# Last pass of a gated linear attention block: two of eight tiles of z transposed on TensorE, engine orders and ternary loads rearranged

## The chip, the core and the metric

One core of a Trainium2 chip runs the whole kernel as one program. The metric is the device time of one execution in microseconds (us); the number for a kernel is the median of its runs. The profile is one execution of the same program, with its own time.

## What is computed

A block of three parts on x of shape (4, 256, 512), 1024 tokens by 512 features, each with a residual:

```python
x = x + 0.5 * ffn(layernorm(x), w_gate, w_up, w_down)      # ternary weights, 1376 inner features
x = x + attention(layernorm(x), Wq, Wk, Wv, Wo, Wg, Win, ...)
x = x + 0.5 * ffn(layernorm(x), w_gate, w_up, w_down)

# attention: 32 query heads, 8 key/value heads, 128 wide, chunks of 128 tokens
q, k = rope(x @ Wq.T), rope(x @ Wk.T)
scores = q_chunk @ k_chunk.T * decay            # causal, within a batch of 256 tokens
y = scores @ (v * dt)  (+ the state of the chunk before, folded into the scores here)
y = y / rms(y) * gnorm_w
z = y * silu(x @ Wg.T)
out = z.reshape(tokens, 32 * 128) @ Wo.T
```

## The kernel before

The tokens lie as eight tiles of 128 on the partitions. The attention runs in eight passes, one for each key/value head with its four query heads. Every matmul of an f32 value is done in three matmuls of rounded f32 parts (hi x hi, lo x hi, hi x lo; `three_pass`, L1361), so a product of 128 x 512 with four steps of 128 is twelve matmuls.

Each pass has steps named by a letter and a number. On TensorE: R0 to R9 project keys and queries, G0 to G7 are the gate products of the tiles, S0 to S11 scores, Y0 to Y7 the products with v, O0 to O7 the products of z with Wo. G and O share two PSUM banks in turn (`mul_free`), and the one of two steps ago must have been read out. On VectorE: C, A, L make the rotated q and k and their lower parts, P multiplies scores by decay, G finishes silu, Y makes z of a tile (L1326), Z the block transpose (L1334), T the lower part of the transposed z (L1341), X adds O's result to x (L1349). On ScalarE: R, K the copies of q and k, E the decay, G tanh, Y the squares, T the upper part of the transposed z (L1278). On GpSimd: R, M the masks of the decay, Y the reciprocal root, W a split of weights.

The product O wants z with features on the partitions. VectorE transposes z in 32x32 blocks (Z), SyncE writes the 256 KB to DRAM (L1175) and loads them back in four DMAs with the blocks in their new places (L1180, its step T), into z's own buffer. ScalarE then multiplies by gnorm into z_t_hi, and VectorE makes z_t_lo, one instruction for each of four heads. Two slots alternate, so Z of a tile waits until the product O of two tiles ago is done (`slot_free`). Each engine does its steps in a list that is written out by hand: `PROLOGUE`, `ORDER` for seven passes, `LAST` for the last one (L941 to L989). Nothing is reordered on the chip; a step that waits holds up all behind it on its engine.

The last pass also prepares the second feed-forward network: B (statistics of x) and N (normalize) on VectorE with N on GpSimd for the root, N on TensorE (four transposes of 128x128 into a bank of t or d, L162), N on ScalarE and D on VectorE for the upper and lower part; and F on TensorE, four early gate products of eight f16 matmuls (F0 and F1 into the banks of y, F2 and F3 into those of the scores). SyncE's F loads the ternary weights of this network from DRAM, 1408 KB each (L1171): F0 gate, F1 up, F2 down. The up products of the network wait until all eight tiles of x are added to.

Of the kernel before, what the change touches and what calls it, by code (L numbers as in the profile page):

```python
# [21 lines left out]
P = 128  # L22
B, L, HID = 4, 256, 512
H, KVH, D = 32, 8, 128
REP = H // KVH
FF = 1376
TOK = B * L
NT = TOK // P
# [911 lines left out]
def steps(text):  # L940
# [33 lines left out]
}  # L974
LAST = {
    "tensor": steps(
        "S1 G2 S2 Y0 S3 R7 Y1 S4 G3 R8 S5 Y2 R9 G4 Y3 O0 S6 S7 O1 Y4 S8 G5 S9 S10 Y5 O2 S11 Y6 O3 N0 G6 Y7 N1 "
        "N2 G7 N3 O4 O5 F0 F1 F2 O6 O7 F3"),
    "scalar": steps(
        "G4 K8 Y3 K9 E6 E7 E8 E9 T2 Y4 E10 G5 Y5 T3 E11 Y6 T4 G6 N0 N1 N2 Y7 T5 G7 N3 T6 T7"),  # L980
    "vector": steps(
        "A6 P4 C7 Y1 L6 Z1 A7 G3 C8 L7 A8 T0 P5 C9 Y2 G4 A9 T1 L8 L9 Z2 X0 B0 P6 Y3 P7 P8 Z3 T2 X1 P9 P10 Y4 "
        "G5 Z4 T3 X2 B1 P11 N0 Y5 B2 Z5 N1 X3 N2 B3 T4 D0 D1 N3 G6 Y6 T5 G7 Y7 D2 D3 Z6 X4 X5 Z7 T6 T7 X6 X7"),
    "gpsimd": steps(
        "W3 Y0 M3 Y1 R7 R8 Y2 R9 M4 Y3 N0 M5 M6 M7 Y4 Y5 N1 N2 N3 Y6 Y7"),
    "sync": steps(
        "R1 Z0 T0 Z1 R2 T1 R3 F0 Z2 T2 Z3 T3 Z4 T4 F1 Z5 T5 F2 Z6 T6 Z7 T7"),
}
NR = 2 + 2 * REP  # L989
SQ = 32  # L990
NZ = 2
NSQ = P // SQ
# [41 lines left out]
def attention(ctx, nc, banks, place, x, ident, x_hi, x_lo, stats, ins, v_dram, g_dram, z_dram, handover, v_stored, q, ternary,  # L1034
# [46 lines left out]
    y_ready, square_done, eps_done, rinv_done = (sig(n, NT) for n in ("y_ready", "square_done", "eps_done",  # L1081
                                                                     "rinv_done"))
    z_done, blocks_done, zhi_done, zlo_done = (sig(n, NT) for n in ("z_done", "blocks_done", "zhi_done", "zlo_done"))
    z_written, z_read = ([sem(f"{w}{n}") for n in range(NZ)] for w in ("z_written", "z_read"))

    def until(eng, sg, g, k):
# [134 lines left out]
    def scalar(act):  # L1221
        head.hi_done.start(act)
        act.wait_ge(table_loaded, 32)
        for what, n, g in passes("scalar"):
            if what == "W":
                if n == 1 and g == 0:
                    act.wait_ge(handover.v_ready, NV)
                split_hi(act, n, g)
            elif what == "R":

                until(act, rot_ready, g, n + 1)
                until(act, rot_done, g, n - 1)
                act.activation(rot_b[0:64, n % 2, :], rot_bank[n % 2][64:128, :], ACT.Copy)
                act.activation(rot_b[64:128, n % 2, :], rot_bank[n % 2][0:64, :],  # L1234
                               ACT.Copy).then_inc(swap_done.sem, 1)
            elif what == "K":
                until(act, rot_done, g, n + 1)
                if n == 0:
                    until(act, score_ready, g, 0)
                elif n == 2 + REP + 1:  # L1240
                    until(act, score_ready, g, 3 * B // 2)
                act.activation(rotated(0, n), rot_a[:, n % 2, :], ACT.Copy).then_inc(qk_hi_done.sem, 1)
            elif what == "E":
                b, m = n // 3, n % 3
                if n == 0 and g == 0:
                    act.wait_ge(handover.dt_step, DT_STEPS)
                if m == 0:

                    until(act, y_ready, g, 2 * b - 2)
                    until(act, mask_done, g, 2 * b + 1)  # L1250
                elif m == 2:
                    until(act, mask_done, g, 2 * b + 2)
                for h in range(REP):
                    if m == 0:
                        rows, bias = g_rows[:, b % 2, h, 0:P], dt(g, NT + 2 * b, h)
                    elif m == 1:
                        rows, bias = g_rows[:, b % 2, h, P:L], dt(g, 2 * NT + b, h)
                    else:
                        rows, bias = g_masked[:, h, :], dt(g, NT + 2 * b + 1, h)
                    last = act.activation(prob[:, b % 2, m, h, :], rows, ACT.Exp, bias=bias)  # L1260
                last.then_inc(decay_done.sem, 1)
            elif what == "G":
                m = mul_at("G", g, n)
                act.wait_ge(mul_ready.sem, m + 1)
                until(act, zlo_done, g, n - 3)
                act.activation(z[:, n % 4, :, :].rearrange("p h e -> p (h e)"), mul_bank[m % 2][:, :], ACT.Tanh,
                               scale=0.5).then_inc(tanh_done.sem, 1)
            elif what == "Y":
                until(act, y_ready, g, n + 1)
                until(act, square_done, g, n)  # L1270
                for h in range(REP):
                    last = act.activation(junk[:, h, :], y_bank[n % 2][:, h * D:(h + 1) * D], ACT.Square,  # L1272
                                          scale=(4.0 / D) ** 0.5, accum_out=sumsq[:, n, h:h + 1])
                last.then_inc(square_done.sem, 1)
            elif what == "T":
                slot, use = z_slot(g, n)
                act.wait_ge(z_read[slot], 16 * NSQ * use)
                act.activation(by_head(z_hi[:, slot, :, :]), landed(n), ACT.Copy,  # L1278
                               scale=gnorm[:, 0:1]).then_inc(zhi_done.sem, 1)
            elif what == "N":  # L1280
                until(act, y_ready, g, NT)
                head.hi(act, n, n)

    def vector(dve):
        head.start_vector(dve)
        dve.wait_ge(table_loaded, 32)
        for what, n, g in passes("vector"):
# [27 lines left out]
            elif what == "G":  # L1315
                m = mul_at("G", g, n)
                zt = z[:, n % 4, :, :].rearrange("p h e -> p (h e)")
                until(dve, tanh_done, g, n + 1)
                dve.scalar_tensor_tensor(out=zt, in0=zt, scalar=1.0, in1=mul_bank[m % 2][:, :],
                                         op0=ALU.add, op1=ALU.mult).then_inc(silu_done.sem, 1)  # L1320
            elif what == "Y":
                until(dve, rinv_done, g, n + 1)
                until(dve, silu_done, g, n + 1)
                for h in range(REP):
                    zt = z[:, n % 4, h, :]
                    last = dve.scalar_tensor_tensor(out=zt, in0=y_bank[n % 2][:, h * D:(h + 1) * D],  # L1326
                                                    scalar=rinv[:, n, h:h + 1], in1=zt,
                                                    op0=ALU.mult, op1=ALU.mult)
                last.then_inc(z_done.sem, 1)
            elif what == "Z":  # L1330
                slot, _ = z_slot(g, n)
                until(dve, z_done, g, n + 1)
                slot_free(dve, g, n)
                dve.transpose(out=z_blocks[slot].rearrange("p (j h a) -> p j h a", j=NSQ, h=REP),  # L1334
                              in_=z[:, n % 4, :, :].rearrange("p h (j c) -> p j h c", j=NSQ)).then_inc(blocks_done.sem, 1)
            elif what == "T":
                slot, _ = z_slot(g, n)
                until(dve, zhi_done, g, n + 1)
                for h in range(REP):
                    head_columns = lambda part: part[:, slot, h, :].rearrange("p (i a) -> p i a", i=NSQ)  # L1340
                    last = dve.scalar_tensor_tensor(out=head_columns(z_lo), in0=landed(n)[:, h, :, :],  # L1341
                                                    scalar=gnorm[:, 0:1], in1=head_columns(z_hi).bitcast(F32),
                                                    op0=ALU.mult, op1=ALU.subtract)
                last.then_inc(zlo_done.sem, 1)
            elif what == "X":
                m = mul_at("O", g, n)
                dve.wait_ge(mul_ready.sem, m + 1)
                until(dve, x_added, g - 1, n + 1)
                dve.tensor_tensor(x[:, n, :], mul_bank[m % 2][:, :], x[:, n, :], ALU.add).then_inc(x_added.sem, 1)  # L1349
            elif what == "B":  # L1350
                until(dve, x_added, g, n + 1)
                head.stats(dve, n)
            elif what == "N":
                head.normalize(dve, n, n, 0)
            elif what == "D":
                until(dve, y_ready, g, NT)
                head.lo(dve, n, n)

    def tensor(pe):
# [17 lines left out]
        for what, n, g in passes("tensor"):  # L1377
# [56 lines left out]
            elif what == "N":  # L1434
                if n == 0:
                    until(pe, cos_done, g, NR)
                head.transpose(pe, n, n, 0)
            elif what == "F":
                pe.wait_ge(q_loaded[0], 16)
                if n < 2:  # L1440
                    until(pe, z_done, g, NT - 1 + n)
                ffn.early_gate(pe, n)
# [112 lines left out]
```

## Time and profile before

| | |
|---|---|
| median of three runs | 1040.98 us (1040.5, 1040.98, 1043.75) |
| the profiled execution | 1040.52 us, of which the span of the trace is 1038.6 |
| TensorE busy | 1024.6 us, 99% of the span |
| VectorE, ScalarE, GpSimd busy | 66%, 54%, 42% |
| chain that ended last | PE 92%, DVE 3%, DMA 3%, issue 1%, SPq 1% |
| mean granted TensorE clock | 0.998 |

Starts are in microseconds from the span's start. A line "L1365" is a line of the kernel. A step of TensorE appears as twelve, three, eight, sixteen or four matmuls; their lengths overlap (0.39 us each with a new one every 0.23). A bracket at the end of a timeline's row gives the idle time of the engine before this instruction and what released it.

### The profile page before, as it was taken

To read this page: it belongs to the slowest core of one execution; us is meant where nothing else is said; L and a number is where in the kernel's file an instruction comes from. 1 tells how busy PE (TensorE), PEld (TensorE's weight loads), DVE (VectorE), ACT (ScalarE), POOL (GpSimd) and SP (SyncE) were. 2 spreads that over 40 slices of the span, in tenths; PEclk is the share of its full clock that TensorE was granted. 3 is DMA by queue.
4 is the path that set the end of the run, shared out by engine and by line. 5 is a ranking of instruction groups with operands and counts; after the bars stand their busy time and mean duration, and the time that the engine had idled before them with its cause. 6 is when DMAs were issued, how large, how long until landed. Compare 5 with 4: busy or idle time off the path is not lost.

```text
span 1038.6 us, 16033 instructions
## 1 busy us (share of the span) xinstructions
PE 1024.6 (99%) x5042; PEld 777.4 (75%) x5042; DVE 690.1 (66%) x1579; ACT 561.2 (54%) x1476; POOL 437.4 (42%) x399
## 2 busy tenths in 40 slices
PE   8999999999999999999999999999999999999998
PEld 6444568888888888888888888888888888754444
DVE  6864632478868786876878678687778878844111
ACT  6644124575756656665665666566576656414310
POOL 1444100464544635454453655544455455214320
PEclk9999999999999999999999999999999999999999
DMA  9311043425424342442424244152423414510001
GB/s 375 166 69 66 1 152 89 150 44 170 116 68 152 102 136 70 151 132 51 163 91 143 61 153 142 42 175 84 139 88 126 142 49 149 172 42 1 0 21 61
DMA packets 82891, 111.76 MB, mean 108 GB/s; under 512 B 7265, under 2 KB 65377, under 8 KB 78721
## 3 DMA queue, kind: packets, MB, share of 16 engines
q1 hardware_dynamic: 82816, 110.85, 33.3%
q8 instruction: 37, 0.61, 0.2%
q14 instruction: 38, 0.30, 0.1%
HBM read 83.30 MB, written 27.53 MB: 107 GB/s over the span
## 4 chain that ended last, share of the span: by engine, by line
PE 92%; DVE 3%; DMA 3%; issue 1%; SPq 1%; ACT 0%; DVEq 0%; ACTq 0%
PE bank_u L1365 32%; PE bank_t L1365 20%; PE bank_g L1421 8%; PE bank_d L553 7%; PE bank_u L348 7%; PE bank_d L1365 6%; PE bank_g L348 5%; PE bank_g L856 4%; PE bank_d L348 1%; DMA raw<-in_w_gate 1%; DMA z_by_blocks<-z_blocks 1%; DMA z<-z_by_blocks 1%; DVE z_t_lo L1341 1%; PE bank_t L162 1%; PE bank_u L875 0%
## 5 line engine op out<-in xcount | busy, mean ns | idle before, releaser
L1200 POOL TENSOR_TENSOR rot_sin<-rot_sin,rotary_and_mask 128x512 f32<-128x512 f32 x80 | 110.5, 1381 | 123.4 <-ACT rot_sin L1234 123.4
L1311 DVE SCALAR_TENSOR_TENSOR prob<-bank_d,stats,prob 128x128 f32<-128x128 f32 x384 | 107.5, 343 | 37.3 <-PE bank_d L1365 23.8
L1365 PE MATMUL bank_u<-wo_hi,z_t_hi 128*128 128x512 f32 x256 | 101.8, 398 | 4.3 <-DVE z_t_lo L1341 3.0
L1341 DVE SCALAR_TENSOR_TENSOR z_t_lo<-z,gnorm,z_t_hi 128x128 fp32r<-128x128 f32 x256 | 92.4, 422 | 17.0 <-ACT z_t_hi L1278 16.9
L1365 PE MATMUL bank_u<-wg_hi,ax_hi 128*128 128x512 f32 x256 | 101.6, 397 | 0.0
L1365 PE MATMUL bank_t<-ax_hi,wq_hi 128*128 128x512 f32 x256 | 100.4, 392 | 0.2 <-DVE rot_cos L1295 0.2
L1365 PE MATMUL bank_u<-wo_lo,z_t_hi 128*128 128x512 f32 x256 | 100.4, 392 | 0.0
L1365 PE MATMUL bank_u<-wo_hi,z_t_lo 128*128 128x512 f32 x256 | 100.2, 392 | 0.0
L1365 PE MATMUL bank_u<-wg_lo,ax_hi 128*128 128x512 f32 x256 | 99.7, 390 | 0.0
L1365 PE MATMUL bank_u<-wg_hi,ax_lo 128*128 128x512 f32 x256 | 99.7, 389 | 0.0
L1365 PE MATMUL bank_t<-ax_lo,wq_hi 128*128 128x512 f32 x256 | 99.6, 389 | 0.0
L1365 PE MATMUL bank_t<-ax_hi,wq_lo 128*128 128x512 f32 x256 | 99.6, 389 | 0.0
L1421 PEld LDWEIGHTS bank_g<-v,prob 128*128 128x128 f32 x768 | 95.5, 191 | 5.0
L1421 PE MATMUL bank_g<-v,prob 128*128 128x128 f32 x768 | 95.9, 274 | 0.0
L509 POOL TENSOR_TENSOR inner_lo_ffn<-prod_ffn,inner_hi_ffn 128x512 f16<-128x512 f32 (+1 forms) x44 | 53.6, 1218 | 87.7 <-ACT inner_hi_ffn L417 87.7
L1278 ACT ACTIVATE z_t_hi<-z,gnorm 128x512 fp32r<-128x512 f32 x64 | 46.2, 721 | 72.1 <-DMA z<-z_by_blocks 71.8
L1215 POOL TENSOR_TENSOR sum_eps<-sumsq,eps 128x4 f32<-128x4 f32 x64 | 21.1, 330 | 149.7 <-ACT squares L1272 149.7
L1260 ACT ACTIVATE prob<-g_rows,stats 128x128 f32<-128x128 f32 x256 | 80.0, 393 | 0.6 <-POOL g_rows L1212 0.2
L463 DVE TENSOR_TENSOR prod_ffn<-bank_u,gate_ffn 128x512 f32<-128x512 f32 x44 | 30.4, 691 | 72.9 <-PE bank_u L348 63.9
L1326 DVE SCALAR_TENSOR_TENSOR z<-bank_g,rinv,z 128x128 f32<-128x128 f32 x256 | 71.7, 342 | 7.6 <-POOL rinv L1217 6.5
L1295 DVE TENSOR_TENSOR rot_cos<-bank_t,rotary_and_mask 128x512 f32<-128x512 f32 x80 | 54.8, 685 | 30.0 <-ACT rot_sin L1234 30.0
L1272 ACT ACTIVATE squares<-bank_g 128x128 f16<-128x128 f32 x256 | 66.7, 275 | 14.9 <-PE bank_g L1421 14.8
(161 smaller groups left out, 2475.7 us busy)
## 6 DMA issues: line engine op xcount, KB each, us to landing
g_rows<-g_rows_dram SPq DMA_DIRECT2D x32, 512.0 KB, 5.9
z_by_blocks<-z_blocks SPq DMA_DIRECT2D x64, 256.0 KB, 2.2
z<-z_by_blocks SPq DMA_DIRECT2D x256, 64.0 KB, 2.1
raw_qo<-in_w_q SPq DMA_DIRECT2D x8, 1024.0 KB, 7.0
raw_g<-in_w_g SPq DMA_DIRECT2D x8, 1024.0 KB, 5.1
raw_qo<-in_w_o SPq DMA_DIRECT2D x8, 1024.0 KB, 5.1
ternary<-q SPq DMA_DIRECT2D x3, 1408.0 KB, 4.8
q<-ternary SPq DMA_DIRECT2D x3, 1408.0 KB, 6.9
```

What stands on the lines that cost most here:

```text
L348: last = pe.matmul(bank[:, cols], self.q[m][:, k, ds(i * P, P)], xs[:, k, s * HALF + cols.start:s * HALF + cols.stop], start=k + part == 0 ...
L509: pool.tensor_tensor(self.inner_lo[part].rearrange("p a n -> p (a n)"), self.prod[:, slot, :], self.inner_hi[part].rearrange("p a n -> p ( ...
L553: last = pe.matmul(self.down_bank[slot][:, cols], inner[:, f, ds(t * P, P)], self.q[2][:, f, cols], start=f + part == 0, stop=f == FT - 1 ...
L1200: pool.tensor_tensor(rot_b[:, n % 2, :], rot_b[:, n % 2, :], sin, ALU.mult).then_inc(sin_done.sem, 1)
L1260: last = act.activation(prob[:, b % 2, m, h, :], rows, ACT.Exp, bias=bias)
L1272: last = act.activation(junk[:, h, :], y_bank[n % 2][:, h * D:(h + 1) * D], ACT.Square, scale=(4.0 / D) ** 0.5, accum_out=sumsq[:, n, h:h ...
L1295: dve.tensor_tensor(rot_a[:, n % 2, :], rot_bank[n % 2][:, :], cos, ALU.mult).then_inc(cos_done.sem, 1)
L1311: last = dve.scalar_tensor_tensor(out=p, in0=s_bank[n % 2][:, h * P:(h + 1) * P], scalar=dt(g, 2 * b + kc, h), in1=p, op0=ALU.mult, op1=AL ...
L1326: last = dve.scalar_tensor_tensor(out=zt, in0=y_bank[n % 2][:, h * D:(h + 1) * D], scalar=rinv[:, n, h:h + 1], in1=zt, op0=ALU.mult, op1=A ...
L1341: last = dve.scalar_tensor_tensor(out=head_columns(z_lo), in0=landed(n)[:, h, :, :], scalar=gnorm[:, 0:1], in1=head_columns(z_hi).bitcast( ...
L1365: last = pe.matmul(out, a(k)[i], b(k)[j], start=k == k_range[0] and n == 0, stop=k == k_range[-1] and n == 2)
L1421: last = pe.matmul(y_bank[n % 2][:, h * D:(h + 1) * D], prob[:, b % 2, m, h, :], v[:, 2 * b + kc, :], start=m == mine[0][0], stop=m == min ...
```

## The change

It touches the last pass alone. The step H6, H7 of TensorE transposes z of tiles 6 and 7, four times 128x128 each, into the banks of t; ScalarE's and VectorE's T of these two tiles read that bank, with one instruction on VectorE in place of four. Z and T of these tiles are gone from VectorE's and SyncE's lists. The lists of all five engines are given anew. SyncE loads the ternary weights F0 behind T2 (it was ahead of Z2), F1 between Z4 and T4 (behind T4 before) and F2 behind T5, as before; R2 is ahead of Z0 (it was behind Z1).

```diff
@@ -974,19 +974,20 @@
 }
 LAST = {
     "tensor": steps(
-        "S1 G2 S2 Y0 S3 R7 Y1 S4 G3 R8 S5 Y2 R9 G4 Y3 O0 S6 S7 O1 Y4 S8 G5 S9 S10 Y5 O2 S11 Y6 O3 N0 G6 Y7 N1 "
-        "N2 G7 N3 O4 O5 F0 F1 F2 O6 O7 F3"),
+        "S1 G2 S2 Y0 S3 R7 Y1 S4 G3 R8 S5 Y2 R9 Y3 O0 G4 S6 S7 O1 S8 Y4 G5 O2 S9 S10 Y5 Y6 S11 G6 O3 N0 Y7 N1 G7 "
+        "O4 N2 H6 O5 N3 O6 H7 F0 F1 F2 O7 F3"),
     "scalar": steps(
-        "G4 K8 Y3 K9 E6 E7 E8 E9 T2 Y4 E10 G5 Y5 T3 E11 Y6 T4 G6 N0 N1 N2 Y7 T5 G7 N3 T6 T7"),
+        "K8 K9 E6 Y3 E7 G4 E8 T2 Y4 E9 G5 E10 T3 Y5 E11 Y6 G6 T4 N0 Y7 N1 G7 T5 N2 T6 N3 T7"),
     "vector": steps(
-        "A6 P4 C7 Y1 L6 Z1 A7 G3 C8 L7 A8 T0 P5 C9 Y2 G4 A9 T1 L8 L9 Z2 X0 B0 P6 Y3 P7 P8 Z3 T2 X1 P9 P10 Y4 "
-        "G5 Z4 T3 X2 B1 P11 N0 Y5 B2 Z5 N1 X3 N2 B3 T4 D0 D1 N3 G6 Y6 T5 G7 Y7 D2 D3 Z6 X4 X5 Z7 T6 T7 X6 X7"),
+        "A6 C7 P4 Y1 G3 L6 A7 Z1 P5 T0 L7 C8 C9 Y2 A8 A9 Z2 L8 L9 X0 T1 P6 P7 G4 Y3 Z3 T2 X1 P8 Y4 B0 Z4 P9 G5 T3 "
+        "P10 X2 B1 P11 N0 Y5 Z5 G6 N1 B2 T4 X3 Y6 N2 G7 D0 T5 B3 D1 X4 N3 T6 D2 Y7 D3 T7 X5 X6 X7"),
     "gpsimd": steps(
-        "W3 Y0 M3 Y1 R7 R8 Y2 R9 M4 Y3 N0 M5 M6 M7 Y4 Y5 N1 N2 N3 Y6 Y7"),
+        "W3 Y0 M3 Y1 R7 M4 R8 Y2 R9 Y3 M5 Y4 M6 M7 N0 Y5 N1 Y6 N2 Y7 N3"),
     "sync": steps(
-        "R1 Z0 T0 Z1 R2 T1 R3 F0 Z2 T2 Z3 T3 Z4 T4 F1 Z5 T5 F2 Z6 T6 Z7 T7"),
+        "R1 R2 Z0 T0 Z1 T1 R3 Z2 T2 F0 Z3 T3 Z4 F1 T4 Z5 T5 F2"),
 }
 NR = 2 + 2 * REP
+TURNED = NT - 2
 SQ = 32
 NZ = 2
 NSQ = P // SQ
@@ -1081,6 +1082,7 @@
     y_ready, square_done, eps_done, rinv_done = (sig(n, NT) for n in ("y_ready", "square_done", "eps_done",
                                                                      "rinv_done"))
     z_done, blocks_done, zhi_done, zlo_done = (sig(n, NT) for n in ("z_done", "blocks_done", "zhi_done", "zlo_done"))
+    z_turned = sem("z_turned")
     z_written, z_read = ([sem(f"{w}{n}") for n in range(NZ)] for w in ("z_written", "z_read"))
 
     def until(eng, sg, g, k):
@@ -1272,6 +1274,12 @@
                     last = act.activation(junk[:, h, :], y_bank[n % 2][:, h * D:(h + 1) * D], ACT.Square,
                                           scale=(4.0 / D) ** 0.5, accum_out=sumsq[:, n, h:h + 1])
                 last.then_inc(square_done.sem, 1)
+            elif what == "T" and g == KVH - 1 and n >= TURNED:
+                slot, _ = z_slot(g, n)
+                act.wait_ge(z_turned, n - TURNED + 1)
+                slot_free(act, g, n)
+                act.activation(z_hi[:, slot, :, :].rearrange("p h t -> p (h t)"), rot_bank[n % 2][:, :], ACT.Copy,
+                               scale=gnorm[:, 0:1]).then_inc(zhi_done.sem, 1)
             elif what == "T":
                 slot, use = z_slot(g, n)
                 act.wait_ge(z_read[slot], 16 * NSQ * use)
@@ -1333,6 +1341,13 @@
                 slot_free(dve, g, n)
                 dve.transpose(out=z_blocks[slot].rearrange("p (j h a) -> p j h a", j=NSQ, h=REP),
                               in_=z[:, n % 4, :, :].rearrange("p h (j c) -> p j h c", j=NSQ)).then_inc(blocks_done.sem, 1)
+            elif what == "T" and g == KVH - 1 and n >= TURNED:
+                slot, _ = z_slot(g, n)
+                until(dve, zhi_done, g, n + 1)
+                dve.scalar_tensor_tensor(out=z_lo[:, slot, :, :].rearrange("p h t -> p (h t)"), in0=rot_bank[n % 2][:, :],
+                                         scalar=gnorm[:, 0:1],
+                                         in1=z_hi[:, slot, :, :].rearrange("p h t -> p (h t)").bitcast(F32),
+                                         op0=ALU.mult, op1=ALU.subtract).then_inc(zlo_done.sem, 1)
             elif what == "T":
                 slot, _ = z_slot(g, n)
                 until(dve, zhi_done, g, n + 1)
@@ -1435,6 +1450,12 @@
                 if n == 0:
                     until(pe, cos_done, g, NR)
                 head.transpose(pe, n, n, 0)
+            elif what == "H":
+                until(pe, z_done, g, n + 1)
+                pe.wait_ge(head.lo_done.sem, head.lo_done.now(0, n - TURNED + 1))
+                for h in range(REP):
+                    last = pe.transpose(rot_bank[n % 2][:, h * P:(h + 1) * P], z[:, n % 4, h, :], ident[:, :])
+                last.then_inc(z_turned, 1)
             elif what == "F":
                 pe.wait_ge(q_loaded[0], 16)
                 if n < 2:
```

## Rows read from the trace of the kernel before

**Rows 1.** Windows, two passes: PE, PEld, DVE, ACT, POOL busy, clock, DMA share, GB/s.
```profile
780.00:862.00 82.00, 82.00 (x406) 69.43 (x406) 63.64 (x155) 50.45 (x146) 39.88 (x34) 1.00 0.29 100
862.00:942.00 80.00, 75.12 (x373) 54.10 (x372) 53.54 (x140) 33.71 (x107) 24.14 (x34) 0.98 0.35 114
```

**Rows 2.** Timeline of TensorE, last pass: start, length, instruction [idle time before, releaser].
```profile
863.65 0.48 PE L1365 MATMUL bank_t<-ax_hi,wq_hi 128*128 128x512 f32 x1
...
874.92 0.50 PE L1365 MATMUL bank_d<-q_hi,k_hi 128*128 128x512 f32 x1 [1.05 <-DVE q_lo L1303]
...
891.48 0.47 PE L1365 MATMUL bank_u<-wo_hi,z_t_hi 128*128 128x512 f32 x1 [0.42 <-DVE z_t_lo L1341]
...
907.60 0.50 PE L1365 MATMUL bank_u<-wo_hi,z_t_hi 128*128 128x512 f32 x1 [1.23 <-DVE z L1319]
...
918.02 0.47 PE L1365 MATMUL bank_u<-wo_hi,z_t_hi 128*128 128x512 f32 x1 [2.17 <-DVE z_t_lo L1341]
...
919.91 0.63 PE L1365 MATMUL bank_u<-wo_lo,z_t_hi 128*128 128x512 f32 x1
...
925.15 0.39 PE L348 MATMUL bank_d<-xT_hi_ffn,q 128*128 128x512 f16 x1
```

**Rows 3.** Chain of work that ended last: start, length, what.
```profile
865.32 4.74 DMA z<-z_by_blocks
...
876.58 2.72 PE bank_u L1365 x12
...
884.97 1.78 PE bank_g L1421 x16
...
896.72 5.02 DMA z_by_blocks<-z_blocks
```

**Rows 4.** Timeline of VectorE, last pass.
```profile
864.24 1.23 DVE L1303 TENSOR_TENSOR q_lo<-rot_cos,q_hi 128x512 fp32r<-128x512 f32 x1
...
889.60 0.71 DVE L1334 STREAM_TRANSPOSE z_blocks<-z 128x512 f32<-128x512 f32 x1 [1.48 <-PE bank_u L1365]
890.23 1.10 DVE L1341 SCALAR_TENSOR_TENSOR z_t_lo<-z,gnorm,z_t_hi 128x128 fp32r<-128x128 f32 x4
891.25 0.68 DVE L1349 TENSOR_TENSOR x<-bank_u,x 128x512 f32<-128x512 f32 x1
...
902.30 0.68 DVE L1319 SCALAR_TENSOR_TENSOR z<-z,bank_u 128x512 f32<-128x512 f32 x1
...
916.74 1.14 DVE L1341 SCALAR_TENSOR_TENSOR z_t_lo<-z,gnorm,z_t_hi 128x128 fp32r<-128x128 f32 x4 [4.36 <-ACT z_t_hi L1278]
```

**Rows 5.** The page's list of DMA issues: writes of z, KB each, us to landing.
```profile
z_by_blocks<-z_blocks SPq DMA_DIRECT2D x64, 256.0 KB, 2.2
```

**Rows 6.** Timeline of SyncE's DMA issues, last pass.
```profile
894.20 0.37 SPq L1171 DMA_DIRECT2D q<-ternary  x1
896.72 0.34 SPq L1175 DMA_DIRECT2D z_by_blocks<-z_blocks  x1
...
912.64 1.75 SPq L1180 DMA_DIRECT2D z<-z_by_blocks  x4
```

**Rows 7.** Timeline of ScalarE, last pass.
```profile
879.20 1.28 ACT L1260 ACTIVATE prob<-g_masked,stats 128x128 f32<-128x128 f32 x4 [3.52 <-POOL g_masked L1212]
...
915.98 0.72 ACT L1278 ACTIVATE z_t_hi<-z,gnorm 128x512 fp32r<-128x512 f32 x1 [9.24 <-DMA z<-z_by_blocks]
```

**Rows 8.** Timeline of TensorE around three of the norm's transposes.
```profile
899.38 0.60 PE L162 MATMUL bank_t<-ident,xn_ffn 128*128 128x128 f32 x4
899.82 0.60 PE L162 MATMUL bank_d<-ident,xn_ffn 128*128 128x128 f32 x4
900.17 0.48 PE L1365 MATMUL bank_u<-wg_hi,ax_hi 128*128 128x512 f32 x1
...
903.00 0.60 PE L162 MATMUL bank_d<-ident,xn_ffn 128*128 128x128 f32 x4
```

**Rows 9.** The loads of tile q, 860 to 925 us.
```profile
DMA to landing us min/median/max: 6.1/6.9/9.5
```

## Prediction

> **What bounds the kernel now.** The page was read first: TensorE is busy for 99% of the span and is 92% of the chain that ended last (the table above), so a change helps only by what TensorE does in less time, or no longer waits for. The windows by pass show where that can be [rows 1]. In the seventh pass TensorE is busy in 82.00 of 82 us: it has no hole. From 862 to 942 us it is busy in 75.12 of 80, and this is the one stretch below full clock (0.98). After 942 comes only the second feed-forward network, which the change doesn't touch.
>
> The timeline of TensorE then gives the holes one by one [rows 2]: 1.05 us ahead of scores S6 (they wait for VectorE's q_lo), 0.42 ahead of O3, 1.23 ahead of O5, 2.17 ahead of O6. They are 4.87 together. The last matmul before a hole is drained (0.39 us long, where the next normally starts 0.23 after it: a product of twelve takes 2.72 [rows 3]), so each hole costs about 0.16 more, 0.64 for four. In the second half of the 2.17 us wait nothing is left to run: early gates F0 to F2 are used up, and O6 and O7 follow, in which matmuls last 0.63 in place of 0.39 [rows 2], the lower of the clock's two levels, 1.2 in place of 2.4 GHz. From O6's start (918.02) to F3's (925.15) are 7.13 us; two products are 5.44, so the lower clock costs 1.69. **The sum of what can be won is 4.87 + 0.64 + 1.69 = 7.20 us.** From R9's start at 863.65 to F3's at 925.15 TensorE takes 61.5 us.
>
> Why O6 is late is read from VectorE, ScalarE and SyncE. A tile of z that goes through DRAM takes a block transpose (the next instruction starts 0.63 later [rows 4]), a write of 2.2 (median [rows 5]), then four loads: issued at 912.64, they let ScalarE go on at 915.98, 3.34 later, after 9.24 idle [rows 6, 7]; ScalarE's copy is 0.72, VectorE's remainder 1.14 [rows 4, 7]. From z to its product that is 0.6 + 2.2 + 3.3 + 0.7 + 1.1 = 7.9 us.
>
> **The change, part by part.**
> 1. *z of tiles 6 and 7 by TensorE.* Added on TensorE: eight transposes of 128x128 f32 with the same operands as the norm's. Four of those step 0.44 and 0.35 us (899.38 to 899.82 to 900.17) [rows 8], so H6 and H7 cost 0.8 to 0.9 together; 0.88 is taken. The trace gives 0.60 for the four as a modelled length, which as an upper end makes 1.2. Removed on VectorE: two block transposes (2 x 0.63), and T as one instruction of 128x512 from PSUM, near the silu product's 0.68 (902.30 [rows 4]), in place of four taking 1.14: 1.26 + 0.9 = 2.2 us of VectorE less. ScalarE's T reads a bank and not the landed tile: 0.6 to 0.72, the same. SyncE loses 2 writes and 8 loads. From z to product the way is now 0.4 (H) + 0.7 + 0.7 and three handovers of about 0.12: 2.2 us in place of 7.9. H waits for the norm's D0 and D1, since it takes their banks; behind it on TensorE stand O5 and F0.
> The page "TensorE: Matmul & The Clock Gate" of the Trainium skill, Part 4, gives about 275 ns for a PE transpose in a kernel. The rows here show four of them in 0.35 to 0.44, one start every 0.1 us. Laid end to end by the page's figure the eight would be an estimated 2.2 us, and the time 1.3 us above the one from the rows.
>
> 2. *TensorE's order.* Same products, only interleaved otherwise: nothing on its own. With product 2.72, scores 0.68 (a quarter of a product), y 1.70 or 0.85 [rows 3] and transposes 0.4, and no wait, the starts are: R9 863.65, Y3 866.4, O0 868.1, G4 870.8, S6 873.5, O1 874.9, S8 877.6, G5 879.1, O2 881.8, S9 884.5, Y5 885.9, Y6 887.6, G6 889.1, O3 891.8, N0 894.5, Y7 894.9, N1 896.6, G7 897.0, O4 899.7, N2 902.4, H6 902.8, O5 903.2, N3 905.9, O6 906.3, H7 909.0, F0 909.4, O7 914.6, F3 917.3. That is 7.8 earlier than now; 1 us of it is no wait: from G6 to O5 products now take up to 2.83 (G7, 900.17 to 903.00 [rows 8]), which I expect to stay.
>
> 3. *VectorE's order.* Replayed with steps of 0.62 for 128x512 and 1.04 for four of 128x128 (889.60, 890.23, 891.25 [rows 4]): P5, which now stands behind Z1, ends at 864.1, ahead of Y3 (866.4). Z2 waits for O0 (871.0), then L8, L9 end at 872.9, ahead of S6 (873.5): the 1.05 hole goes, because G4 stands before S6 and the silu product and X0 don't stand before L9. T1 ends at 874.6, ahead of O1 by 0.2. X1 at 880.7 (O2 881.8), P9 886.4 (Y6 887.6), X2 889.8 (O3 891.8), Y5 893.2 (Y7 894.9). Z4 waits 1.0 for O2 and Z5 1.5 for O3 (until 894.7). From there VectorE has sixteen steps without a pause: Z5 G6 N1 B2 T4 X3 Y6 N2 G7 D0 T5 B3 D1 X4 N3 T6, 11 us, and reaches N1 at 896.4 (TensorE 896.6), X3 899.0 (899.7), D0 901.7 (H6 902.8), T5 902.8 (O5 903.2), N3 905.3 (905.9), T6 905.9 (906.3). Slack is 0.2 to 1 us all along. **Here VectorE is late next**: what it loses beyond 0.2 to 0.4, TensorE waits for. Lower end 0, upper end 3 us (three or four steps at the 1.23 that one q_lo took, 0.6 more than the others [rows 4], and one late load of a microsecond). I take 0.3.
>
> 4. *ScalarE and GpSimd.* ScalarE waited 3.52 us at E8 for GpSimd's M5 [rows 7], which stood behind N0; now it stands ahead of N0, and the wait shrinks. It is worth nothing by itself: even at today's 879.20 + 1.28 E8 ends at 880.5, and P8, which uses it, comes at 880.7. GpSimd's N1 to N3 move behind Y5 to Y7, each a step of some 1 us in ScalarE's shadow: N1's input is ready at 890.6, its use is at 896.0.
>
> 5. *Ternary loads.* F0 moves behind T2, F1 ahead of T4, F2 stays behind T5. Behind T2's loads F0 could at most slow them to the 4.74 that a load once took with others in flight [rows 3], 1.4 over 3.34: T2 would be there at 878.5, VectorE asks at 879.0. A write issued 2.5 us behind F1 (896.72 after 894.20 [rows 6]) landed after 5.02 [rows 3], 7.5 after F1's issue. So Z3's write (issued 879.0, F0 at 875.5) lands near 883 to 884 and T3 near 886.4 to 887.3; VectorE asks at 887.0, and its product starts only at 891.8. F1 at 885.8 stands ahead of T4's loads, which SyncE issues when Z4's write is done; they land near 893.5, and ScalarE has 2.2 us, VectorE 3.1, before either is late. Cost 0, covered by these; without them it is one for one. The same goes for the waits: T4's loads have Z5 behind them in SyncE's list, which is not due before 894.7.
>
> **Sum.** 4.87 + 0.64 + 1.69 - 0.88 - 0.3 = 6.0 us. The profiled execution took 1040.52 (span 1038.6); less 6.0 is 1034.5. It lies 0.5 below the median of the three runs, 1040.98, and on the lowest (1040.5); the forecast is for that level.
>
> **Rivals.**
> *A, VectorE becomes the bound.* For it: the sixteen steps without a pause, with 0.4 us of slack. Against: most of the same kinds of steps run at 0.62 and 1.04 now [rows 4]. Four slow steps at +0.6, less 0.4, are 2.0 more: gain 4.0, 1036.5. Chance 0.17.
> *B, the clock falls all the same.* For it: it fell at about 919.5, when TensorE had been busy in most of the 12 us before but for 1.23 and 2.17 of waits [rows 2], so it doesn't take much. Against: without these holes TensorE is as busy as in the seventh pass (82.00 of 82, clock 1.00 [rows 1]). Price 1.69 to 2.5, so 1036.6. Chance 0.12.
> *C, the ternary load holds T4 (slower).* Place: F1 ahead of T4. If T4's four loads were served one after another at the 5.02 us of rows 3, they would land at 887.5 + 20 = 907.6, 14.1 later than reckoned; less 2.2 of slack that is 11.9, so 6.0 - 11.9: 1046.4. It decides from a landing 8.2 us after 893.5, about 16 after F1's issue; q loads took 6.1 to 9.5 to land [rows 9]. For it: 5.02 for one transfer, 4.74 for another. Against: the loads run side by side, 3.34 for four [rows 6, 7]. Chance 0.04.
> A small loss in several places, within 0.3% of now, keeps 0.05. That H does nothing is not a case: the lists hold no Z6 and Z7.
>
> **Numbers.** 0.3% (3.1 us) is about what a measurement of this kernel can tell from no change. Forecast case: 0.62, 1033.2 to 1036. Range for 8 in 10: down to 1032.8, where all waits go and part of the slow products too (gain 7.7), up to 1038.0, which takes in A and B. Chances: faster 0.86 (forecast, most of A and B), same 0.10, slower 0.04.
>
> **What would show it.** Right: F3 starts at 918 to 919.5, no wait of TensorE over 0.5 between 866 and 919, granted clock 1.00 there, DVE busy throughout 895 to 908, H6 in about 0.4 us and H6 to O6 under 4. Wrong: idle time ahead of O4, O5 or O6 put down to VectorE (A), matmuls of 0.63 (B), T4 of ScalarE after 896 (C), or transposes at 0.2 and more each.

## The result

| | before | after |
|---|---|---|
| median | 1042.37 us (1040.5 to 1043.81, 4 runs) | 1034.8 us (1033.94 to 1035.1, 4 runs) |
| the profiled execution | 1040.52, span 1038.6 | 1033.94, span 1031.7 |

The ratio is 0.9927, with a 95% interval of 0.9906 to 0.9949: faster, by 7.6 us. 1034.5 was forecast, in a range of 1032.8 to 1038.0. The profiled executions differ by 6.6 us; a fourth run of the kernel before moved its median up by 1.4.

The spans of the two profiled executions differ by 6.9 us. The time of an execution holds something outside the span from the first to the last instruction: 1.9 to 2.0 us in all 82 recorded executions of kernels whose tiles 6 and 7 go through DRAM, 2.2 to 2.7 in the four of the changed kernel, and 2.0 to 4.6 in the other kernels with the turn. So 0.3 to 0.8 us of the gain is lost outside the span. No trace shows on what.

### The profile page after: what moved, and what is told of

It is laid out like the page before. It is cut to its first block, busy times and chain, and to the rows that moved or that the text cites. A ratio compares the mean times of both kernels' runs of the same rounds, so it can differ in the third digit from the quotient of the medians.

```text
span 1031.7 us, 16033 instructions
## 1 busy us (share of the span) xinstructions
PE 1022.3 (99%) x5050; PEld 777.9 (75%) x5050; DVE 688.1 (67%) x1571; ACT 561.6 (54%) x1476; POOL 442.5 (43%) x399
## 4 chain that ended last, share of the span: by engine, by line
PE 96%; DVE 2%; DMA 1%; issue 0%; SPq 0%; ACT 0%; DVEq 0%; ACTq 0%
PE bank_u L1380 34%; PE bank_t L1380 20%; PE bank_g L1436 8%; PE bank_d L553 7%; PE bank_u L348 7%; PE bank_d L1380 6%; PE bank_g L348 6%; PE bank_g L856 4%; PE bank_d L348 2%; DMA raw<-in_w_gate 1%; PE bank_t L162 1%; PE bank_u L875 0%; DVE wq_lo L1298 0%; DVE z_t_lo L1356 0%; ACT wq_hi L1138 0%
## 5 line engine op out<-in xcount | busy, mean ns | idle before, releaser
L1219 POOL TENSOR_TENSOR rinv<-sum_eps,neg_half 128x4 f32<-128x4 f32 x64 | 71.1, 1112 | 5.0
```

Source lines behind the costliest of these rows:

```text
L1219: pool.tensor_tensor(rinv[:, n, :], sum_eps[:, n, :], power[:, :], ALU.pow).then_inc(rinv_done.sem, 1)
```

## The profile after

The windows of the changed kernel, in the order of [rows 1] (TensorE, its weight loads, VectorE, ScalarE, GpSimd, clock, DMA share, GB/s):

```profile
862.00:935.00 73.00, 73.00 (x380) 54.10 (x379) 51.24 (x133) 33.79 (x107) 23.24 (x33) 1.00 0.31 103
```

The last pass has no hole left: TensorE is busy in 73.00 of 73 us, at full clock (and in 80.00 of the 80 from 862 to 942, where it was 75.12 at 0.98). The timeline of TensorE shows the steps that were named; no row of it from 862 to 925 has a bracket:

```profile
863.51 0.48 PE L1380 MATMUL bank_t<-ax_hi,wq_hi 128*128 128x512 f32 x1
...
873.57 0.39 PE L1380 MATMUL bank_d<-q_hi,k_hi 128*128 128x512 f32 x1
...
892.15 0.39 PE L1380 MATMUL bank_u<-wo_hi,z_t_hi 128*128 128x512 f32 x1
...
900.30 0.39 PE L1380 MATMUL bank_u<-wo_hi,z_t_hi 128*128 128x512 f32 x1
...
903.03 0.60 PE L162 MATMUL bank_d<-ident,xn_ffn 128*128 128x128 f32 x4
903.47 0.60 PE L1457 MATMUL bank_t<-ident,z 128*128 128x128 f32 x4
903.83 0.47 PE L1380 MATMUL bank_u<-wo_hi,z_t_hi 128*128 128x512 f32 x1
...
907.03 0.48 PE L1380 MATMUL bank_u<-wo_hi,z_t_hi 128*128 128x512 f32 x1
...
915.30 0.58 PE L1380 MATMUL bank_u<-wo_hi,z_t_hi 128*128 128x512 f32 x1
...
918.24 0.39 PE L348 MATMUL bank_d<-xT_hi_ffn,q 128*128 128x512 f16 x1
```

R9 starts at 863.51 and F3 at 918.24: 54.73 us, where it was 61.50 [rows 2]. The difference of 6.77, and 0.14 that R9 came earlier, are the 6.9 us of the span. From here on the time from R9's start to F3's is the measure of each kernel, since it leaves out all that the change doesn't touch. (R9 itself starts anywhere from 863.51 to 864.71 us in the thirteen profiles, so up to 1.2 us of a difference can lie ahead of it.) The four transposes of N2 and of H6 step 0.44 and 0.36 (903.03, 903.47, 903.83). The first matmul of O7 took 0.58 and the others 0.39; the clock was full there (1.00).

In the kernel before, the first matmul of S6 behind its hole starts at 874.92 [rows 2] and the next one 0.34 later, where the step is 0.23 otherwise:

```profile
875.26 0.39 PE L1365 MATMUL bank_d<-q_lo,k_hi 128*128 128x512 f32 x1
```

VectorE in the changed kernel (Z4, Z5, N1, T5, T6):

```profile
884.97 0.71 DVE L1342 STREAM_TRANSPOSE z_blocks<-z 128x512 f32<-128x512 f32 x1 [1.03 <-PE bank_u L1380]
...
895.15 0.71 DVE L1342 STREAM_TRANSPOSE z_blocks<-z 128x512 f32<-128x512 f32 x1 [1.47 <-PE bank_u L1380]
...
896.36 0.53 DVE L153 TENSOR_SCALAR xn_ffn<-x,mean_var,rstd 128x512 f32<-128x512 f32 x1
...
902.34 1.14 DVE L1356 SCALAR_TENSOR_TENSOR z_t_lo<-z,gnorm,z_t_hi 128x128 fp32r<-128x128 f32 x4
...
905.86 0.75 DVE L1347 SCALAR_TENSOR_TENSOR z_t_lo<-bank_t,gnorm,z_t_hi 128x512 fp32r<-128x512 f32 x1
```

Z4 and Z5 waited 1.03 and 1.47 us for O2 and O3, as replayed. T6 on the bank took 0.75, against 1.14 for T5. It ended at 906.61 and O6, which needs it, began at 907.03.

ScalarE's T1, E8, T4 and T6, and SyncE's issues of F0, Z3, T3, Z4, F1, T4:

```profile
870.16 0.72 ACT L1286 ACTIVATE z_t_hi<-z,gnorm 128x512 fp32r<-128x512 f32 x1 [2.44 <-DMA z<-z_by_blocks]
...
876.83 1.28 ACT L1262 ACTIVATE prob<-g_masked,stats 128x128 f32<-128x128 f32 x4 [1.06 <-POOL g_masked L1214]
...
894.40 0.72 ACT L1286 ACTIVATE z_t_hi<-z,gnorm 128x512 fp32r<-128x512 f32 x1 [1.45 <-DMA z<-z_by_blocks]
...
904.22 0.68 ACT L1281 ACTIVATE z_t_hi<-bank_t,gnorm 128x512 fp32r<-128x512 f32 x1
```

```profile
876.08 0.43 SPq L1173 DMA_DIRECT2D q<-ternary  x1
879.13 0.34 SPq L1177 DMA_DIRECT2D z_by_blocks<-z_blocks  x1
883.55 1.75 SPq L1182 DMA_DIRECT2D z<-z_by_blocks  x4
885.71 0.34 SPq L1177 DMA_DIRECT2D z_by_blocks<-z_blocks  x1
886.15 0.37 SPq L1173 DMA_DIRECT2D q<-ternary  x1
887.86 1.80 SPq L1182 DMA_DIRECT2D z<-z_by_blocks  x4
```

Z3's write, 3 us behind F0, let T3 go 4.42 later (879.13 to 883.55), where Z4's, ahead of F1, needed 2.15. T4's tile was there at 894.40, 8.25 after F1's issue.

## The experiments

Times of R9 to F3 come from the one profile of each kernel. The comparisons with the kernel before carry 2 to 3 us of its own spread: its executions went from 1040.0 to 1045.0 us, and its profiles are of executions near the lower end.

### One part alone

**Only the turn on TensorE**, in the old lists:

```diff
-"... N2 G7 N3 O4 O5 F0 F1 F2 O6 O7 F3"          (TensorE)
+"... N2 G7 N3 O4 O5 H6 F0 H7 F1 F2 O6 O7 F3"
-"... D2 D3 Z6 X4 X5 Z7 T6 T7 X6 X7"             (VectorE)
+"... D2 D3 X4 X5 T6 T7 X6 X7"
-"... Z5 T5 F2 Z6 T6 Z7 T7"                      (SyncE)
+"... Z5 T5 F2"
```

> Only H6 and H7 are added to the old lists (Z and T of tiles 6 and 7 out of the DRAM way), orders and ternary loads as before. Theory: this takes away the 2.17 us hole ahead of O6 with its 0.16 and the low clock behind it (1.69) and adds 0.88, so 3.1 us less than before; from R9's start to F3's 58.4 us (61.5 before, 54.7 after), the holes of 1.05, 0.42 and 1.23 stay. Rival 1 (the orders do all, the DRAM way is not the bound): 0 to 0.9 us slower than before. Rival 2 (the low clock comes from the earlier holes as well): the clock still falls, 1.4 us less than before, 60.1 us.

Measured: 1039.55 us (11 runs), ratio 0.9968 (0.9957 to 0.998). Its profile's TensorE:

```profile
875.82 0.50 PE L1380 MATMUL bank_d<-q_hi,k_hi 128*128 128x512 f32 x1 [0.89 <-DVE q_lo L1311]
...
909.00 0.50 PE L1380 MATMUL bank_u<-wo_hi,z_t_hi 128*128 128x512 f32 x1 [1.70 <-DVE z L1327]
...
923.39 0.39 PE L348 MATMUL bank_d<-xT_hi_ffn,q 128*128 128x512 f16 x1
```

R9 (864.71) to F3 is 58.68 us, 2.8 less than before; 58.4 was expected. No hole and no low clock at O6 and O7, while holes stand ahead of S6, O3 and O5 as before (0.89, 0.42, 1.70). So the turn is worth what stood around O6, and no more. In the medians it is 3.5 us.

**Only the lists and the loads**, tiles 6 and 7 through DRAM:

```diff
-TURNED = NT - 2
+TURNED = NT
-"... O4 N2 H6 O5 N3 O6 H7 F0 F1 F2 O7 F3"       (TensorE)
+"... O4 N2 O5 N3 F0 F1 F2 O6 O7 F3"
-"... T5 B3 D1 X4 N3 T6 D2 Y7 D3 T7 X5 X6 X7"    (VectorE)
+"... T5 Z6 B3 D1 X4 N3 D2 Y7 Z7 D3 X5 T6 T7 X6 X7"
-"... N2 T6 N3 T7"                               (ScalarE)
+"... N2 N3 T6 T7"
-"... Z5 T5 F2"                                  (SyncE)
+"... Z5 T5 F2 Z6 T6 Z7 T7"
```

> New orders and ternary loads, but tiles 6 and 7 go through DRAM as before (no H). Theory: all holes up to O5 are gone; N3 ends at 906.6, F0 waits about 2.2 us for D3 at 908.8, F0 to F2 run to 914.0, O6 (ready at 911) to 916.7, O7 needs no wait (ready at 916.2), F3 starts 56.0 us after R9: 5.5 us less than before if the clock stays, 1.3 more than after. With a clock that falls after the 2.2 us hole it is 57.7 us, 3.8 less than before. Rival (the turn on TensorE carries the gain, the orders only the first three holes): 2.17 us ahead of O6 and the low clock stay, 2.9 us less than before, 58.5 us.

Measured: 1037.93 us (6 runs), ratio 0.9955 (0.994 to 0.997).

```profile
909.78 0.38 PE L348 MATMUL bank_g<-xT_hi_ffn,q 128*128 128x512 f16 x1 [2.39 <-DVE xT_lo_ffn L174]
...
910.82 0.63 PE L348 MATMUL bank_g<-xT_hi_ffn,q 128*128 128x512 f16 x1
...
922.13 0.39 PE L348 MATMUL bank_d<-xT_hi_ffn,q 128*128 128x512 f16 x1
```

R9 (863.51) to F3 is 58.62 us. By the number alone the rival had it (58.5), but not by the mechanism: all holes up to O5 are gone, O6 and O7 wait for nothing, and the only hole is the one expected ahead of F0, 2.39 us for D3, with eight matmuls at the low clock behind it. Against my 57.7 for the case with a falling clock it is 0.9 more, and all of that stands ahead of F0, 46.3 us after R9 in place of 45.4: VectorE, with Z6 and Z7 among its steps, ended D3 at 909.63. In the profiles each half of the change alone gives 2.8 and 2.9, together 6.8: without the turn the new lists have no work for TensorE between N3 and D3, and it is O6 that fills this place. That the whole is more than its halves rests on these single profiles. The medians do not show it: 3.5 and 5.1 us for the halves, 7.6 for the whole (8.3 against the same runs of the kernel before).

### The price of the turn

```diff
-for h in range(REP):
+for h in (*range(REP), *range(REP)):
     last = pe.transpose(rot_bank[n % 2][:, h * P:(h + 1) * P], z[:, n % 4, h, :], ident[:, :])
```

> H6 and H7 of the changed kernel do each of their four transposes twice: eight more transposes. Theory (each starts 0.11 us after the one before): H6 and H7 take 0.88 us each, F3 is 0.88 us later, nothing else waits: span 1032.6. Rival (0.27 us each, one after the other): 2.2 us later. Rival 2 (covered by a wait behind it): no change.

Measured: 1035.17 us (1034.71 to 1035.53, 6 runs), 0.4 above the changed kernel's median. The doubled H6 and the product behind it:

```profile
904.21 1.04 PE L1457 MATMUL bank_t<-ident,z 128*128 128x128 f32 x8
905.01 0.48 PE L1380 MATMUL bank_u<-wo_hi,z_t_hi 128*128 128x512 f32 x1
...
919.89 0.39 PE L348 MATMUL bank_d<-xT_hi_ffn,q 128*128 128x512 f16 x1
```

H6 takes 0.80 in place of 0.36. R9 (864.25) to F3 is 55.64, 0.91 more than in the changed kernel, for eight transposes: 0.11 us each. The 0.27 us that the trace gives as the length of one overlaps with the next. The span, 1033.3, is 1.6 above the changed kernel's, more than the 0.9 of this stretch: this execution was late by 0.7 already at R9 (864.25 after 863.51).

### The ternary loads

**Loads back where they were**, in the new lists:

```diff
-"R1 R2 Z0 T0 Z1 T1 R3 Z2 T2 F0 Z3 T3 Z4 F1 T4 Z5 T5 F2"
+"R1 R2 Z0 T0 Z1 T1 R3 F0 Z2 T2 Z3 T3 Z4 T4 F1 Z5 T5 F2"
```

> The changed kernel with the ternary loads where they were: F0 ahead of Z2, F1 behind T4. Theory (the places of the loads are worth nothing, slack covers them): no wait of TensorE in the last pass, same span within 0.3 us. Rival (F0 ahead of Z2 delays T2 and with it O2): Z2's write lands 5 to 7 us later than 2.4, T2 at 882 or later in place of 878, O2 waits 1.5 to 4 us.

Measured: 1038.58 us (6 runs), ratio 0.9959 (0.9944 to 0.9974), 3.8 above the changed kernel's median. My theory fell, the rival held:

```profile
869.15 0.51 SPq L1173 DMA_DIRECT2D q<-ternary  x1
872.39 0.33 SPq L1177 DMA_DIRECT2D z_by_blocks<-z_blocks  x1
879.17 1.74 SPq L1182 DMA_DIRECT2D z<-z_by_blocks  x4
```

```profile
884.98 0.50 PE L1380 MATMUL bank_u<-wo_hi,z_t_hi 128*128 128x512 f32 x1 [2.34 <-DVE x L1364]
...
921.40 0.39 PE L348 MATMUL bank_d<-xT_hi_ffn,q 128*128 128x512 f16 x1
```

Z2's write, 3.2 us behind F0, let T2 go 6.78 later in place of 2.4. X1, behind T2 on VectorE, was late, and O2 waited 2.34 us. R9 (864.04) to F3 is 57.36, 2.6 more. F1 behind T4 made no hole. The old lists hid F0 there, since Z2's write came only at 875.5, 9 us after F0; the new ones bring it to 872, and would have lost 2.6 of the 6.8 us without the move of F0. This run has the hole of 2.34 us and no matmul at the low clock behind it.

**Two loads ahead of T4:**

```diff
-"... Z4 F1 T4 Z5 T5 F2"
+"... Z4 F1 F2 T4 Z5 T5"
```

> The changed kernel with F2 moved ahead of T4, so that two ternary loads (2.8 MB) stand ahead of T4's loads. Theory (ring order, 7 us for each load): T4's tile is there at 886.1 + 14.5 = 900.6 and not at 894.4; ScalarE's T4 is 6 us later, VectorE asked at 897.6, so T4 there is 3.7 us late, TensorE waits 3.5 to 4.5 us ahead of O4 or before; span 1035.5 to 1036.2. Rival (loads of different DMAs share the engines evenly): T4 at 896 to 897, no wait, same span.

Measured: 1036.25 us (1035.74 to 1037.77, 6 runs). ScalarE's T4 and TensorE's O4:

```profile
898.84 0.73 ACT L1286 ACTIVATE z_t_hi<-z,gnorm 128x512 fp32r<-128x512 f32 x1 [5.50 <-DMA z<-z_by_blocks]
```

```profile
901.40 0.50 PE L1380 MATMUL bank_u<-wo_hi,z_t_hi 128*128 128x512 f32 x1 [0.54 <-DVE x L1364]
...
919.63 0.39 PE L348 MATMUL bank_d<-xT_hi_ffn,q 128*128 128x512 f16 x1
```

T4's tile came at 898.84, 4.4 later than in the changed kernel, not 6.2 (ring order) and not 2 (even shares). TensorE waited 0.54, and R9 (863.90) to F3 is 55.73, 1.0 more; the median is 1.5 above the changed kernel's. So 2.8 MB ahead of four loads cost 1 us in this stretch and not the 3.5 to 4.5 expected: VectorE's T4 came at 899.60, 2.0 later than in the changed kernel, and most of that was slack. Rival C of the prediction would have needed far more.

**F1 ahead of Z4's write:**

```diff
-"... T3 Z4 F1 T4 Z5 T5 F2"
+"... T3 F1 Z4 T4 Z5 T5 F2"
```

> The changed kernel with F1 ahead of Z4's write. Theory: Z4's write lands 7.5 us after F1's issue, at about 892.8, T4's loads at 896.2, where ScalarE has room until 896.8 and VectorE asks at 897.6: TensorE waits at most 0.3 us, same span. Rival (no room): 1.8 us longer.

Measured, one run: 1034.54 us, R9 (863.95) to F3 (918.68) 54.73 us, to the hundredth the changed kernel's. T4's loads went at 892.08 and were there at 895.35; nothing waited.

### The load of g_rows and the hole ahead of S6

**R3 later**, in the new lists:

```diff
-"... T1 R3 Z2 T2 F0 ..."
+"... T1 Z2 R3 T2 F0 ..."
```

> The changed kernel with R3 (512 KB of g_rows, issued right behind T1's loads) moved behind Z2. T1 was there 4.6 us after its issue, and I had reckoned 3.3. Theory (R3 issued behind T1 slows it): T1 is there at 868.9 and not 870.2. Rival (something else, such as the instruction fetch or the reads themselves): stays at 870.2. Span the same in both, since O1 had room.

Measured, one run: 1034.3 us, R9 to F3 54.73. T1's tile was there at 869.96, 4.15 after its issue. Other kernels with the new lists and R3 right behind T1 had 4.08 to 4.70, so R3 is not what slows it. What does is open; no run left out anything else.

**R2 early, alone**, in the old lists:

```diff
-"R1 Z0 T0 Z1 R2 T1 R3 F0 Z2 T2 ..."
+"R1 R2 Z0 T0 Z1 T1 R3 F0 Z2 T2 ..."
```

> The kernel before with one step of SyncE moved: R2 (512 KB of g_rows) ahead of Z0, as in the changed kernel; all else as before. In profiles of the old lists T1's tile was there 5.9 to 7.1 us after its loads were issued, in those of the new lists 4.1 to 4.6. Theory (R2, issued 1.9 us ahead of T1's loads, slows them): T1 is there 4.1 to 4.6 after its issue, ScalarE's G4, VectorE's L9 and TensorE's S6 come 1 to 2 us earlier, the hole of 1.05 ahead of S6 is gone; the other holes stay; 1 to 2 us less than before, in the median. Rival (it is F0 right behind T1 that slows it): 6 to 7 us still, the hole stays, same time.

Measured: 1039.97 us (12 runs), ratio 0.998 (0.9972 to 0.9989). T1's tile was there at 868.63, 4.64 after its issue (863.99), with F0 behind it as before. Five profiles with R2 right ahead of it had 5.80 to 7.09, so it is R2 that slowed it and not F0. The hole ahead of S6 is gone. What became of it:

```profile
907.00 0.50 PE L1365 MATMUL bank_u<-wo_hi,z_t_hi 128*128 128x512 f32 x1 [1.81 <-DVE z L1319]
...
908.49 0.57 PE L1365 MATMUL bank_u<-wo_hi,z_t_hi 128*128 128x512 f32 x1
...
917.54 0.47 PE L1365 MATMUL bank_u<-wo_hi,z_t_hi 128*128 128x512 f32 x1 [0.72 <-DVE z_t_lo L1341]
...
921.45 0.47 PE L1365 MATMUL bank_u<-wo_hi,z_t_hi 128*128 128x512 f32 x1 [0.92 <-DVE z_t_lo L1341]
...
924.26 0.39 PE L348 MATMUL bank_d<-xT_hi_ffn,q 128*128 128x512 f16 x1
```

The hole ahead of O5 grew from 1.23 to 1.81, and the low clock came behind it (908.49) in place of behind O6's. O6 and O7 then waited 0.72 and 0.92. R9 (863.81) to F3 is 60.45, 1.05 less than before: about the length of the closed hole, though the holes and the low clock behind it have all shifted. The other holes did not stay as expected.

### The low clock

**The hole filled**, in the kernel before (18 matmuls whose result no one reads):

```diff
-"... F0 F1 F2 O6 O7 F3"
+"... F0 F1 F2 V0 O6 O7 F3"
+elif what == "V":
+    ffn.warm(pe, 18)
```

> The kernel before with 18 matmuls of 128x128 on ones (no one reads them) between F2 and O6, about 1.9 us of work in the hole of 2.2 us. Theory (the clock falls because TensorE stood still there): O6 starts as before, the clock stays at full, O6 and O7 take 5.5 us and not 7.1: 1.7 us less than before. Rival (the earlier holes or the work itself bring the clock down): no change, matmuls of 0.63 stay.

Measured: 1043.98 us (11 runs), ratio 1.0013 (1.0001 to 1.0024): no gain.

```profile
875.83 0.50 PE L1365 MATMUL bank_d<-q_hi,k_hi 128*128 128x512 f32 x1 [2.08 <-DVE q_lo L1303]
...
876.72 0.63 PE L1365 MATMUL bank_d<-q_hi,k_hi 128*128 128x512 f32 x1
...
918.65 4.18 PE L318 MATMUL bank_d<-ones 128*128 128x128 f32 x36
...
923.27 0.47 PE L1365 MATMUL bank_u<-wo_hi,z_t_hi 128*128 128x512 f32 x1 [0.44 <-DVE z_t_lo L1341]
...
927.21 0.47 PE L1365 MATMUL bank_u<-wo_hi,z_t_hi 128*128 128x512 f32 x1 [0.93 <-DVE z_t_lo L1341]
...
930.03 0.39 PE L348 MATMUL bank_d<-xT_hi_ffn,q 128*128 128x512 f16 x1
```

The edit did not do what it was meant to do. The 18 matmuls stand in the trace as 36 and take 4.18 us, not the 1.9 expected, so they are longer than the hole of 2.17 us that they were to fill. O6 began 4.62 us after their start in this execution. With T6's loads at their usual 3.3 to 3.5 us (915.64 is their issue; here they took 5.59) T6 would have been ready some 2 us before the filler's end, by an estimate from these rows.

The clock stayed full at O6 and O7, as I expected, but nothing was won: O6 waited another 0.44 and O7 0.93 for VectorE's T6 and T7. The low clock came at 876.72, behind the 2.08 us hole of S6. That hole was twice as long as in [rows 2], since T1's loads took 7.1 us to be there. R9 (863.54) to F3 is 66.49 us, 5.0 more than before. So this run shows that the clock can stay full at O6 and O7, but not what a filler of the right length would win.

**The kernel before again**, twice:

> The kernel before, unchanged, for another profile: its executions go from 1040.0 to 1045.0 us, those of the changed kernel from 1033.9 to 1035.1. Theory (the spread is the landing of z's loads in the last pass, which the holes pass on in full, and the low clock behind them): a longer execution differs from the first profile only between 862 and 930 us, in the holes ahead of S6, O5, O6, O7 and in the length of the low clock. Rival: it differs elsewhere, in the first 860 us.

> The same as the run before, for a third profile, with the same two theories.

Measured: 1041.11 and 1040.89 us. R9 (863.61 and 863.79) to F3 was 61.90 and 61.50, with holes ahead of S6 of 0.80 and 1.38 and ahead of O5 of 1.73 and 1.31. In the second one the clock never fell:

```profile
908.17 0.50 PE L1365 MATMUL bank_u<-wo_hi,z_t_hi 128*128 128x512 f32 x1 [1.31 <-DVE z L1319]
...
918.58 0.47 PE L1365 MATMUL bank_u<-wo_hi,z_t_hi 128*128 128x512 f32 x1 [2.15 <-DVE z_t_lo L1341]
...
922.48 0.47 PE L1365 MATMUL bank_u<-wo_hi,z_t_hi 128*128 128x512 f32 x1 [0.92 <-DVE z_t_lo L1341]
...
925.29 0.39 PE L348 MATMUL bank_d<-xT_hi_ffn,q 128*128 128x512 f16 x1
```

From O6's start to F3's it took 6.71 us, where it was 7.13 at the low clock: only 0.42 less, since O7 now waited 0.92 for T7. At low clock O6 lasts so long that T7 is done by its end, so most of the one loss takes the place of the other. The stretch from R9 still took the same 61.50 us, because the holes ahead of S6 and O5 were 0.41 longer together.

Both executions came from the low end of the spread, so what makes one of 1044 us is not settled. The recorded clocks give a lead that no profile follows: of the 50 executions of the kernel before that were measured beside these experiments, the 13 with a mean granted clock of 0.993 or 0.995 all took 1043.5 to 1044.4 us, while those with 0.998 have a median of 1041.4. The one profile of a long execution with the old lists up to F2 is that of the filled hole (1045.44 us): there it was the landing of T1, the low clock behind it, and the filler itself.

## Why the prediction was right

| term of the sum | forecast | from the two profiles |
|---|---|---|
| the four holes of the kernel before, with what each costs around it | 4.87 + 0.64 = 5.51 | 6.20 |
| the low clock at O6 and O7 | 1.69 | 1.34 |
| added transposes | -0.88 | -0.86 |
| VectorE late | -0.3 | 0 |
| small differences elsewhere | | 0.09 |
| sum | 6.0 | 6.77 |

1. **What could be won** (7.20, less the turn's 0.88). R9 to F3 went from 61.50 to 54.73: 6.77. The column on the right compares, step by step, the time from each step's start to the next one's in the two profiles. The forecast's 6.0 is 0.8 short. The 0.3 set aside for VectorE wasn't used, and two terms had the wrong size, with errors that partly cancel. A hole costs 0.30 to 0.36 us more than its length and not 0.16, since the first matmul behind it is slow too (0.34 to the next in place of 0.23, at S6). And O6 and O7 went from 7.13 us to 2.85 + 2.94 = 5.79, not to 5.44. A full clock alone would not have won the 1.34: in the run in which it didn't fall, O6's start to F3's was only 0.42 shorter, as O7 waited 0.92 for T7. The change wins the rest because T7 no longer goes through DRAM. The replay of TensorE's list (7.8 less 1 of slow products) had 6.8 and was nearer than the sum; the prediction did not set the two side by side.
2. **The turn.** 0.88 reckoned, 0.91 measured on eight more transposes. The 275 ns that the Trainium skill's page "TensorE: Matmul & The Clock Gate", Part 4, gives for one agrees with the trace as a length (270 to 273 ns for the eight of H6 and H7). The estimate of 2.2 us from laying them end to end did not come: back to back they cost 0.11 us each.
3. **TensorE's order.** Reckoned and measured starts: S6 873.5 and 873.57, O3 891.8 and 892.15, O4 899.7 and 900.30, O6 906.3 and 907.03, F3 917.3 and 918.24. The 0.9 of drift is mostly the slow products, which I had expected to stay: G7 still takes 2.84 (to 900.30), O5 2.85 (903.83 to 906.68), O7 2.94.
4. **VectorE late next** (rival A). N1 ended at 896.89 and T6 at 906.61, 0.5 and 0.7 behind the reckoned 896.4 and 905.9. TensorE had drifted as much itself and came to N1 at 897.10 and to O6 at 907.03, so 0.2 and 0.4 of slack were left and it never waited. A did not happen, but not by much.
5. **ScalarE and GpSimd.** E8's wait shrank from 3.52 to 1.06, at no gain, as said.
6. **Ternary loads at no cost.** Right for the places that the change gives them, and shown by the kernel with F2 ahead of T4. What the step didn't see is that F0's move was needed: put back, it costs 2.6 us. T1's loads were reckoned at 3.3 us and took 4.58 (865.58 to 870.16); O1 and S6 had the room.
7. **The clock** (rival B). It did not fall in the last pass: no hole, no fall. Rival C did not happen either, and even two loads ahead of T4 cost 1 us, where rival C supposed 11.9 for one.
8. **The level.** The sum was made from one profiled execution at the low end of a kernel that spreads over 5 us. The median gain is 7.6 and not the 6.5 that the forecast meant by it, since the four runs of the changed kernel spread over 1.2 only. The likely reason, argued and not shown, is that its slack takes up what the old lists passed on of the landing times; the lower granted clocks of the long executions may be the same thing or another. That the median ended within 0.3 us of the forecast is partly luck. The profiled execution came out at 1033.94, 0.6 below it, by the 0.9 us of span that the sum missed less 0.3 outside the span, and the median lies 0.9 above that execution.

## What to carry to other kernels

When TensorE bounds a kernel and a stretch has holes, lay its list out without waits, replay the next busiest engine against it, and look where its slack is smallest; here that gave every start within 1 us. Price the move of a large DMA also against the list that it is left in: a short write issued 1.2 to 3.5 us behind 1.4 MB held up the step behind it by 1.5 to 4.8 us more than the usual 2.0, and that counts only if the new order wants it sooner. Don't credit a low clock behind a hole in full: see whether the next wait takes its place. And look in the trace how long a filler really takes before reading anything from it.

## What the runs showed of the hardware

- In the last pass the clock fell to the lower of its levels after holes of 1.81, 2.08, 2.17, 2.30 and 2.39 us, for seven to nine matmuls, and did not fall after holes of 2.15 and 2.34 us or any up to 1.73. In no profile did it fall there without a hole; the length of the hole alone doesn't tell.
- A hole in a full stretch cost TensorE 0.30 to 0.36 us more than its own length, at each of the four holes of the kernel before, against the same steps of the changed kernel.
- Four loads of z took 3.3 us from issue to use with nothing in their way (T6 in the kernel before; once, in the run with the filled hole, 5.6 at the same place), 4.1 to 4.7 where T1 stands, and 5.8 to 7.1 with the 512 KB of g_rows issued 1.9 us ahead. F0 issued 2.8 us behind them made no difference, in the one profile that shows it.
- A transpose of 128x128 f32 on TensorE is 0.27 us long and costs 0.11 us in a row of eight.
- Four loads with 1.4 MB issued ahead were there 8.25 us after that issue, with 2.8 MB ahead 12.3 us after.
